# Loading the node numbers of the left-out columns as runs of 512 bytes, with strided register loads

## What was changed

`xs` gets eight partitions for five: for each of the two groups in 16 whose columns are left out, the whole group of 512 numbers is laid on four partitions of 128 numbers each. Two DMAs load it at the beginning of layer 0, each in 96 runs of 512 bytes. A column's numbers then stand 4 apart, and the registers read 8 of them with a stride of 4 numbers. The four loads near the end of layer 0 are gone.

```diff
-        xs = sb("xs", [1 + COLS, OWN_GROUPS, P], I32)
+        xs = sb("xs", [2 * J, OWN_GROUPS, P], I32)
...
-            def numbers(eng, rows, column, group):
-
-                at = src[0:OWN_GROUPS * PACE * GROUP].rearrange(
-                    "(a m g p j) -> g j a m p", a=1, g=PACE, p=P, j=J)[group, column]
-                with nc.allow_non_contiguous_dma("the indices of columns that Pool leaves out"):
-                    eng.dma_start(xs[rows:rows + 1], at).then_inc(numbers_in, 16)
-
-            def load_numbers(i, k):
-
-                if layer == 0 and not is_loop(i) and k == (OWN_GROUPS - 1) * PACE + SHIFT:
-                    for c in range(COLS):
-                        numbers(sp, 1 + c, J - COLS + c, PACE - 1)
+            def load_numbers():
+
+                for n, group in enumerate((PACE - 1 - SHIFT, PACE - 1)):
+                    of_groups = src[0:OWN_GROUPS * PACE * GROUP].rearrange("(m g q e) -> g q m e", g=PACE, q=J, e=P)[group]
+                    sp.dma_start(xs[n * J:(n + 1) * J], of_groups).then_inc(numbers_in, 16)
+
+            def numbers_of(n, m, column, first):
+
+                q, at = divmod(first, P // J)
+                return xs[n * J + q:n * J + q + 1, bass.ds(m, 1), at * J + column:(at + CHUNK - 1) * J + column + 1:J
+                          ].rearrange("a m r -> a (m r)")
...
                 if layer == 0 and not is_loop(i) and k + SHIFT == PACE:
-                    numbers(sp, 0, 0, PACE - 1 - SHIFT)
-                    sp.wait_ge(numbers_in, 16)
-                at = xs[0:1, bass.ds(m, 1), first:first + SP_ROWS].rearrange("a m r -> a (m r)")
+                    sp.wait_ge(numbers_in, 32)
                 nodes = nc.values_load_multi_w_load_instructions(
-                    at, engines=[sp.engine], min_val=0, max_val=N - 1,
+                    numbers_of(0, m, 0, first), engines=[sp.engine], min_val=0, max_val=N - 1,
...
-                    at = xs[1 + c:2 + c, bass.ds(m, 1), first:first + CHUNK].rearrange("a m r -> a (m r)")
                     nodes = nc.values_load_multi_w_load_instructions(
-                        at, engines=[eng.engine], min_val=0, max_val=N - 1,
+                        numbers_of(1, m, J - COLS + c, first), engines=[eng.engine], min_val=0, max_val=N - 1,
...
-                stages["sp"] = stages["sp"] + [(-EARLY, fetch_single), (0, load_numbers)]
+                stages["sp"] = stages["sp"] + [(-EARLY, fetch_single)]
...
                         weights()
+                        if layer == 0:
+                            load_numbers()
                         run_together(sp, stages["sp"], nodes["sp"])
                         ended()
-                        if layer == 0:
-                            sp.wait_ge(numbers_in, 16 * (1 + COLS))
```

More of the change, by code:

```diff
@@ L801, in edge_stages @@
             if by_sp:
-                stages["sp"] = stages["sp"] + [(-EARLY, fetch_single), (0, load_numbers)]
+                stages["sp"] = stages["sp"] + [(-EARLY, fetch_single)]
                 stages["act"] = [(-3, lambda i, k: put_half(0, i, k)),
                                  (-1, lambda i, k: put_half(1, i, k))] + stages["act"]
-            return stages, gathers_end, flushed, counted, seg_ok, numbers_in if by_sp else None
+            return stages, gathers_end, flushed, counted, seg_ok, load_numbers if by_sp else None
         def normalise(ph, sem, n):
@@ L1295, in together @@
                     own = {"bank": ps(sem.name + "own", [P, J, P], ph), "put": sem("own_put"), "gelu": sem("node_gelu")}
-                stages, gathers_end, flushed, counted, seg_ok, numbers_in = edge_stages(
+                stages, gathers_end, flushed, counted, seg_ok, load_numbers = edge_stages(
                     layer, ph, sem, se, win_at, own, True)
```

## The program it belongs to

```python
# layer 0
msg = relu(concat(x[src], edge_attr) @ W_msg + b_msg)
mean_msg = segment_sum(msg, dst) / max(counts, 1)
h = relu(layer_norm(concat(x, mean_msg) @ W_upd + b_upd) * gamma + beta + x)
x = _layernorm(x + h)
# layer 1
h = gelu(layer_norm(x)) @ W_conv
agg = segment_sum(h[src] * dinv[src] * dinv[dst], dst)     # self loops too
f = layer_norm(x + agg + b_conv)
x = _layernorm(x + x + gelu(gelu(f @ W1 + b1) @ W2 + b2))
```

## Baseline

| what | value |
|---|---|
| time, median of 3 | 3886.8 us |
| the profiled execution: its time / its span | 3883.74 us / 3879.8 us |
| Pool busy | 2843.3 us (73% of the span), 2999 instructions |
| ScalarE busy | 1829.7 us (47%) |
| VectorE busy | 1955.7 us (50%) |
| TensorE (matmul) busy | 2515.2 us (65%) |
| layer 0, by Pool's gathers | 72.6 to 1996.3 us |
| layer 1, Pool's first gather | 2036.8 us |

### Profiler output for the unedited kernel

The page is one execution under the profiler, slowest core; times in us unless marked ns, Lnnn a source line. Parts: engine busy times, 40 slices in busy tenths (PEclk is TensorE's granted clock), DMA queues, the critical chain, the costliest instruction groups (busy, mean ns, idle before and its releaser), DMA issues. The chain is left out here.

```text
span 3879.8 us, 104413 instructions
## 1 busy us (share of the span) xinstructions
PE 2515.2 (65%) x15247; PEld 2244.8 (58%) x15247; DVE 1955.7 (50%) x9756; ACT 1829.7 (47%) x10061; POOL 2843.3 (73%) x2999
## 2 busy tenths in 40 slices
PE   5777777767777776777665556556655655655655
PEld 5666666767666666666554445445544544544544
DVE  4445544554445444554354555555555555555552
ACT  2333333333333333333335665665665666666662
POOL 4777777777777777777747777777777777777774
PEclk7888877787877888878775555655555655655656
DMA  7444444344444444444642222222222222222221
GB/s 186 118 115 117 118 122 116 113 119 121 116 113 116 124 117 113 116 118 119 101 84 61 61 64 62 63 64 62 60 67 61 61 67 61 61 67 61 61 66 42
DMA packets 207403, 354.39 MB, mean 91 GB/s; under 512 B 78282, under 2 KB 86229, under 8 KB 206788
## 3 DMA queue, kind: packets, MB, share of 16 engines
q0 software_dynamic: 95552, 195.88, 20.1%
q10 hardware_dynamic: 58798, 104.82, 9.6%
q1 hardware_dynamic: 52438, 48.44, 4.8%
HBM read 323.28 MB, written 25.60 MB: 90 GB/s over the span
## 5 line engine op out<-in xcount | busy, mean ns | idle before, releaser
L590 POOL DMA_INDIRECT both_got<-table,both_idx x2986 | 2818.6, 944 | 983.1 <-issue 883.8
L752 PE MATMUL both_window<-both_hot,both_got 128*128 128x64 f32 x3128 | 690.9, 397 | 755.0 <-issue 443.4
L752 PEld LDWEIGHTS both_window<-both_hot,both_got 128*128 128x128 f32 x3128 | 643.1, 305 | 824.5 <-issue 534.9
L686 ACT COPY both_cols_t<-table_t 128x1 f32 x7680 | 819.0, 187 | 477.2 <-issue 476.2
L686 DVE COPY both_cols_t<-table_t 128x1 f32 x4608 | 553.1, 154 | 409.4 <-issue 408.5
L774 DVE TENSOR_TENSOR both_msg<-both_ps_p,both_got 128x512 f32<-128x512 f32 x391 | 270.0, 690 | 926.8 <-DMA both_got<-table,both_idx 730.1
L719 ACT ACTIVATE both_msg<-both_msg 128x512 f32<-128x512 f32 x391 | 246.1, 629 | 969.8 <-DVE both_msg L774 958.0
L752 PE MATMUL both_window<-both_hot,both_msg 128*128 128x64 f32 x3128 | 474.8, 303 | 304.9 <-DVE both_hot L763 151.5
L752 PEld LDWEIGHTS both_window<-both_hot,both_msg 128*128 128x128 f32 x3128 | 451.0, 222 | 340.2 <-DVE both_hot L763 168.6
L732 PE MATMUL both_ps_p<-wm,both_eaT 128*128 128x128 f32 x3128 | 509.5, 317 | 0.0
L732 PEld LDWEIGHTS both_ps_p<-wm,both_eaT 128*128 128x128 f32 x3128 | 478.1, 233 | 0.0
(11 more groups left out here) (138 smaller groups left out, 2059.9 us busy)
## 6 DMA issues: line engine op xcount, KB each, us to landing
both_ea<-in_edge_attr ACTq DMA_DIRECT2D x390, 256.0 KB
both_single<-table SPq DMA_DIRECT2D x5888, 0.5 KB
both_got<-table,both_idx POOLq DMA_INDIRECT x2986
xb<-in_x SPq DMA_DIRECT2D x24, 256.0 KB, 6.4
table<-tb SPq DMA_DIRECT2D x24, 256.0 KB, 3.8
both_xb<-in_x SPq DMA_DIRECT2D x24, 256.0 KB
x_dram<-both_x SPq DMA_DIRECT2D x24, 256.0 KB
table<-both_u SPq DMA_DIRECT2D x24, 256.0 KB
```

The source lines that it names most:

```text
L590: pool.indirect_dma_start(out=got[:, s, j, :], out_offset=None, in_=table, in_offset=bass.IndirectOffsetOnAxis(ap=idx[:, s, j:j + 1], axis ...
L686: copied = act.copy(to, row_of) if eng is act else dve.tensor_copy(to, row_of)
L752: last = pe.matmul(win_sum[k % 2], rows, hot[:, k % 4, j, :], start=(j == 0), stop=(j == J - 1))
```

## Expected

Pool was taken to bound both layers, with strided register loads costing about the same. Removing the four late loads wins 5.3 us at the end of layer 0: 3886.8 - 5.3 = 3881.5 us, range 3877 to 3887.5.

## Timing with the edit

New time over old: 1.303, so slower.

The changed kernel takes 5065.6 us (median of 4 runs, 5064.9 to 5066.8) against 3887.8 us before, a ratio of 1.303 with a 95% interval of 1.301 to 1.305. The profiled span grew by 1181.3 us, from 3879.8 to 5061.1.

A forecast was written before the change was run, and what follows sets the result against it.

The forecast's parts named there:

- the strided register loads: Layer 1, ScalarE: strided loads expected to take about the same as the 547 ns before, leaving layer 1 bound by Pool.
- The strongest way to the other side: Layer 1: strided loads 0.3 us slower, ScalarE bounds, loses 4.5 us in each of 24 rounds, about 3989 us; slower: 0.07.
- The four late loads of single 4-byte numbers: Near layer 0's end: they saturate DMA from 1920 to 1960 us and delay the last add; removal wins 5.3 us.
- The early loads: Start of layer 0: two small loads ahead of the first gathers, said to cost next to nothing.
- the first 4-byte load: Layer 0, 70 to 90 us: saturates DMA and starves TensorE and VectorE, but Pool issues on; the end doesn't move.

## Review

### Why the prediction was wrong

The forecast was 3881.5 us, within 3877 to 3887.5, with a chance of 7% for slower; the kernel took 5065.6 us against 3887.8.

**The step that failed: the strided register loads were expected to take "about the same" as the contiguous ones.** This was an assumption with no row behind it, and it set the whole outcome: layer 1 did not stay bound by Pool, as the forecast had it, and neither did layer 0. ScalarE, VectorE and SyncE read node numbers into registers, 8 at a time, to fetch or copy rows that Pool leaves out. A register load of 8 numbers side by side took 547 ns on ScalarE, 598 on VectorE and 690 on SyncE. With a stride it took 1763, 1836 and 1827 ns, as one instruction still. With the changed kernel's early loads and new tile kept and 8 numbers side by side read in each load (those of other nodes, as many as before), the loads were back at 550, 598 and 690 ns and the kernel took 3878.2 us. With the same start addresses and every second number read, it took 5019.6 us (one run). The stride is the main cause: these 1141 us of the 1187 that the changed kernel lost over 3878.2 are its alone. The last 46 us came with the changed kernel's stride of four and different start addresses for each column, and their cause stays open.

The trace of the kernel before had a row by which the price could have been bounded: VectorE's register load of a single number, in the tile view of `base_i`:

```profile
L777 DVEq TENSOR_LOAD <-base_i x782: 299/308/1920, 92.6 to 3840.3; - x196
```

Seven further numbers side by side cost 598 - 308 = 290 ns, 41 ns each. Seven further numbers with a stride cost 1836 - 308 = 1528 ns, 218 ns each; the whole load costs three quarters of eight loads of one (8 x 308 = 2464 ns). A stride of two cost the same 1762 ns on ScalarE as a stride of four, so it isn't the distance. That each number is then fetched by itself is the simplest reading of this; the runs show the prices, not the mechanism. The Trainium skill ("Runtime: NRT & Kernel Launch", section Instruction fetch mechanics) says that a register load costs about 200 ns a register even in bulk, and it says so of loads from HBM. The 218 ns of the strided loads from SBUF here are close to it; the 41 ns of the loads side by side are not, and there the measurement decides. The Trainium skill ("SBUF — State Buffer", section SBUF: two separate sides) says that accesses within one 16-byte line are at full bandwidth and each new line pays a penalty. By that rule a stride of two numbers should cost clearly less than a stride of four; the register loads here show no such difference.

**The strongest way to the other side was named, but four times too small and on one engine only.** It said: ScalarE's loads 0.3 us slower, above 7.5 us of slack for a round of 16 groups, 3989 us. The direction, the engine of layer 1 and the slack were right. The loads were 1.22 us slower, 48.6 us for the 40 of a round; the round grew from 73.7 to 115.0 us, by 41.3, so the slack was 7.3 us. With strided loads on ScalarE and VectorE alone the kernel took 4824.8 us.

**SyncE was left out of the sum.** The forecast priced the slower load for ScalarE alone. SyncE makes 16 of these loads for 16 groups and issues 128 single-row DMAs between them. With 1.14 us more on each load, 18.2 us a round, its round took 91.0 us where Pool needs 78.7 in layer 0, and layer 0 became 230 us longer. By these numbers I estimate that it had had only some 6 us to spare (91.0 - 18.2 = 72.8 us of 78.7). With strided loads on SyncE alone the kernel took 4429.3 us. The two effects don't add up, since both engines are slow side by side in layer 1: 4429.3 + 4824.8 less twice 3878.2 would be 1498 us of loss, and the changed kernel lost 1187 over those 3878.2.

**The four late loads of single 4-byte numbers hold TensorE up, and the end of layer 0 comes later for it, by 5.3 us: right in mechanism, and the size in part by luck.** With register loads of numbers side by side and the late loads gone, the stretch of saturated DMA engines and the catching up behind it are gone too. The last add of layer 0 starts at 1997.6 and not at 2004.9 us, and the next layer 5.1 us earlier. The whole is 7.8 us by the medians (3886.0 to 3878.2, interval 0.1% to 0.3%) and 4.8 us by the profiled spans; single runs of the kernel before lie between 3882.0 and 3891.8, and what the medians have above the 5 us of the traces stays open. The forecast expected 5 to 6.4 us at the add, and less for node work that competes there. 7.3 us were won at the add, and 2.2 were given back because TensorE ran the last work of the layer at half its clock, which was not foreseen. Two misses cancelled.

**The early loads cost next to nothing, and the first 4-byte load had cost nothing either: right.** The DMA engines are no longer saturated from 70 to 90 us, and Pool's rate from 80 to 90 us is what it was, 7.56 us busy in 10 for 7.55.

### What to carry to other kernels

A register load of several numbers is cheap only where they lie side by side: lay them out so once, when the tile is written, and not each time they are read. The kernel before did this with DMAs of single numbers, which cost it 5 to 8 us; a strided engine copy was not tried. Before a change trades a one-time cost for a different form of an instruction that runs thousands of times, multiply: 1.22 us more on each of the 960 loads of ScalarE alone is 1167 us, far more than the 5 to 8 us that the late DMAs had cost. Where no row has a price for the new form, a wide bound on it belongs in the range. Register loads count as nobody's busy time, so add them to the busy time of every engine that makes them before calling the rest slack, and do the same for an engine that only issues DMAs, as SyncE here.

### What the hardware showed that was not expected

- Register loads on VectorE: one number 308 ns, eight side by side 598 ns, eight with a stride of two or of four numbers 1835 or 1836 ns.
- Strides of 8 and 16 bytes cost the same, on all three engines within 3 ns.
- TensorE's clock over the last work of layer 0 was higher where it came out of a backlog. With it, the granted clock was 1.00 (2.4 GHz) from 2002 to 2010 us; without it, after an idle time of 3.73 us, 0.50 (1.2 GHz) from 1999 to 2009 us, and 8 matmuls of 128x128 took 2.08 us instead of 1.16.
